# A graph network's second stage on one core: the row of places and the edge weights are read from a PSUM bank by the two wide one-hot operations

## The chip, the cores and the metric

The kernel runs on one core of one Trainium2 chip. The metric is the device time of one execution in microseconds (us); lower is better. The engines are named as in the profile: PE (TensorE's matmuls), PEld (its weight loads), DVE (VectorE), ACT (ScalarE), POOL (GpSimd) and SP (SyncE).

## The reference

Two layers work on 6250 nodes of 256 features and 106250 directed edges (50000 random pairs both ways and a loop per node, sorted by their target `dst`). Each layer adds a graph network and a linear attention to the node features, and then a mixture of experts. The change lies in the second layer, whose graph part gives each edge a weight by a softmax over the edges of one target, and whose experts are eight small networks of which each node takes two:

```
edge_index = jnp.stack([src, dst])
...
xn = _layernorm(x, axis=-1)
x = x + _L1_gnn_ref(xn, edge_index, ...) + _L1_mix_ref(xn[None], ...)[0]
x = x + _L1_ffn_ref(_layernorm(x, axis=-1)[None], ...)[0]
...
def _L1_gnn_ref(x, edge_index, W, b, mag_w, mag_b, attn_w):
    ...                                        # h: a vector per node
    scores = h_src @ a_s + h_tgt @ a_t
    mx = jnp.maximum(jax.ops.segment_max(scores, tgt, num_segments=N), -1000000000.0)
    ex = jnp.exp(scores - mx[tgt])
    se = jax.ops.segment_sum(ex, tgt, num_segments=N)
    attn_weights = ex / (se[tgt] + 1e-10)
    agg = jax.ops.segment_sum(h_src * attn_weights[:, None], tgt, num_segments=N)
    h_combined = h + agg
    ...                                        # tanh of its length, cut at a largest norm
def _moe(tokens, router_w, w1, b1, w2, b2):
    ...                                        # combine: shares of the best two experts
    for e in range(E):
        h = jax.nn.gelu(tokens @ w1[e] + b1[e], approximate=False)
        y = h @ w2[e] + b2[e]
        out = out + combine[:, e:e + 1] * y
```

## The kernel before

Nodes are cut into 50 tiles of 125 rows (T), and two tiles make a pair (25 pairs, `PAIRS`); u is 0 or 1 for the tile in its pair. The edges that end in a tile are held in a window of 18 columns (CH) of 128 edges. The program has two stages of this kind, one for each layer; the trace has the first in its first 2050 us and the second, the one that is changed, from about 2130 us to its end at 3512 us. A third block between them, behind a flag, is not run with this input.

For a tile t of the second stage:

- `gather_h` on POOL copies 18 columns of sender numbers (L1547) and issues 18 indirect DMAs (L1550), each of which fetches one row of `htab` for each of 128 edges into `ring[:, u]`. There is one such buffer for each u, so the gather for the next pair's tile u may begin when this pair's tile u has been summed (`c_agg`). POOL does nothing else in this stage; it takes the tiles in order, u = 0, 1, 0, 1.
- `edge_exp` on ACT (L1995) takes the exponential of a column of each gathered row into `hk[:, u]`: 18 numbers per partition.
- `one_hot` on DVE (L2083) compares `relw`, the place of each edge's target in the tile, with `iota`, the numbers 0 to 124: 18 x 125 = 2250 results per partition into `hot`. It needs nothing of the gather.
- `edge_weights` on DVE (L2091) multiplies `hot` by `hk`, again 2250 results per partition, into `big` (which the trace calls kT_all, since it lies in that tensor).
- `weighted_sums` on PE (L1903) multiplies `big` by `ring`, 18 matmuls (36 records in the trace), into PSUM bank u.

Then `combine`, `ball_norm`, ACT's `tanh`, `ball_scale` and `x3` on DVE, a transposition and the router's logits on PE, and `router` and `shares` on DVE make the input and the expert shares of a pair. Its eight experts follow: for expert e, `hidden` on PE (L1947), `gelu` on ACT (L2034), a second product on PE (L1966) and `add_expert` on DVE (L2212).

Each engine works through a `body(j, front, post, ahead)` written out by hand, once for each pair j, in a loop for j = 1 to 23 and written out for the first and the last two. A body does the experts of pair j, the front part of pair j + 1 and the edges of pair j + 2. On PE the order is: hidden 0 and 1, the expert shares turned (L1932), their biases (L1938), `weighted_sums(j+1, 1)`, then second product 0, hidden 2, `mixer` (L1912), product 1, hidden 3, product 2, hidden 4, product 3, hidden 5, `weighted_sums(j+2, 0)`, a transposition (L271), product 4 and so on. On ACT `edge_exp(j+2, 0)` and `tanh(j+1)` stand between gelu 2 and gelu 3, and `edge_exp(j+2, 1)` at the end. On DVE `one_hot(j+2, 0)` stands ahead of `combine(j+1)`, `edge_weights(j+2, 0)` after `ball_scale`, `one_hot(j+2, 1)` after `add_expert(3)`, and `edge_weights(j+2, 1)` between `add_expert` 6 and 7. An engine works in its order; a wait in front of one operation holds up all behind it.

Of the eight PSUM banks the second stage uses 0 and 1 (sums), 2 and 6 (hidden), 4 and 5 (second products) and 7 (the rest). Bank 3 is not used there.

Of the kernel before, what the change touches and what calls it, by code (L numbers as in the profile page):

```python
# [17 lines left out]
ALU = mybir.AluOpType  # L18
# [6 lines left out]
D = 256  # L25
KD = D // P
T = 125
# [3 lines left out]
CH = 18  # L31
# [21 lines left out]
def col(ap, n):  # L53

    return ap.unsqueeze(2).to_broadcast([ap.shape[0], ap.shape[1], n])


def mid(ap, n):

    return ap.unsqueeze(1).to_broadcast([ap.shape[0], n, ap.shape[1]])  # L60
# [16 lines left out]
def gps_kernel(nc, a, out):  # L77
    ctx = ExitStack()
    with ctx:
        def sb(name, shape, dt=F32):  # L80
            return ctx.enter_context(nc.sbuf_tensor(name, shape, dt))

        def sem(name):
            return ctx.enter_context(nc.semaphore(name))

        def again(semaphore):


            reused.append(semaphore)
            return semaphore  # L90
# [25 lines left out]
        hot = sb("hot", [P, 2, CH, T], F16)  # L116
        big = kT_all[:, 0:2 * CH * T].rearrange("p (u c d) -> p u c d", u=2, c=CH)
# [7 lines left out]
        iota = sb("iota", [P, T])  # L125
# [52 lines left out]
        ps = [ctx.enter_context(nc.psum_tensor(f"ps{i}", [P, 512], F32)) for i in range(8)]  # L178
# [77 lines left out]
        def wait(engine, semaphore, value):  # L256

            if not isinstance(value, int) or value > 0:
                engine.wait_ge(semaphore, value)
# [1236 lines left out]
        c_hot = again(b_hot)  # L1496
        c_xb = again(b_xb)
        c_E = again(b_lin)
        c_P = again(b_x1)
# [211 lines left out]
        hk = sb("hk", [P, 2, CH])  # L1711
# [141 lines left out]

        v_flat = v_all[:, :, :].rearrange("p t d -> p (t d)")
        xf1, x4, squared = (v_flat[:, n * 2 * D:(n + 1) * 2 * D].rearrange("p (u d) -> p u d", u=2)
                            for n in range(3))

        with nc.Block() as block:  # L1860
# [208 lines left out]
            def _(dve):  # L2069
# [10 lines left out]
                def one_hot(i, u):  # L2080
                    t = i * 2 + u
                    wait(dve, c_P, t - 1)
                    dve.tensor_tensor(hot[:, u, :, :], col(relw[:, bass.ds(t * CH, CH)], T),  # L2083
                                      mid(iota[:, :], CH), ALU.is_equal).then_inc(c_hot, 1)

                def edge_weights(i, u):
                    t = i * 2 + u
                    wait(dve, c_hot, t + 1)
                    wait(dve, c_E, t + 1)
                    wait(dve, c_agg, t - 1)  # L2090
                    dve.tensor_tensor(big[:, u, :, :], hot[:, u, :, :], col(hk[:, u, :], T), ALU.mult).then_inc(c_P, 1)  # L2091

                def combine(i):

# [105 lines left out]
                def add_expert(j, e):  # L2200
                    n = EX * j + e
                    wait(dve, c_Y, n + 1)
                    if e == 0:
                        wait(dve, c_wE, j + 1)
                        wait(dve, c_x3, 5 * (j + 1))
                    if e == EX - 1:
                        wait(dve, c_out, 16 * j)
                    source = xf1 if e == 0 else acc
                    target = x4 if e == EX - 1 else acc
                    for u in range(2):  # L2210
                        wait(dve, c_acc, 2 * n - 1 + u)
                        dve.scalar_tensor_tensor(target[:, u, :], bank2(4 + e % 2)[:, u, :], wE[:, u, e:e + 1],  # L2212
                                                 source[:, u, :], ALU.mult, ALU.add).then_inc(c_acc, 1)

                def body(j, front, post, ahead):
                    keep_weights(j)
                    add_input(j)
                    if ahead:
                        one_hot(j + 2, 0)
# [8 lines left out]
                    if ahead:  # L2228
                        edge_weights(j + 2, 0)
# [4 lines left out]
                    if ahead:  # L2234
                        one_hot(j + 2, 1)
# [7 lines left out]
                    if ahead:  # L2243
                        edge_weights(j + 2, 1)
                    add_expert(j, 7)

                one_hot(0, 0)
                edge_weights(0, 0)
                one_hot(0, 1)
                edge_weights(0, 1)  # L2250
# [34 lines left out]
```

## Time and profile before

| what | value |
|---|---|
| median of 3 runs | 3515.95 us (3513.97 to 3516.26) |
| the profiled execution | 3513.85 us, span 3511.7 us |
| mean granted TensorE clock | 0.945 of full speed |
| busy share of the span | PE 88%, PEld 73%, POOL 59%, DVE 57%, ACT 30% |

The span is the time from the first to the last instruction of the profiled execution; 2.15 us of its time lie outside of it. Busy shares are means over two stages and the set-up between them; what holds up the changed stage is read from views of that stretch alone. A DMA_INDIRECT on POOL is the time that POOL takes to issue one gather; the data land later.

### The profile page before, as it was taken

What the parts mean: (1) busy time and instruction counts of PE and PEld (TensorE: products, weight loads), DVE (VectorE), ACT (ScalarE), POOL (GpSimd) and SP (SyncE); (2) the same over time, 40 slices, a digit from 0 to 9 for tenths busy, and PEclk for the clock granted to TensorE, in tenths of its full rate; (3) what the DMA queues carried; (4) which work ended last, traced back from release to release, by engine and by line L of the source; (5) the groups of instructions that cost most, each with busy time, mean ns of one, the idle gap of its engine ahead of it and who ended that gap; (6) DMA issues with size and microseconds to landing.
All of it is one profiled execution on the core that took longest, in us unless ns stands there. A gap on an engine that the chain in (4) does not pass through costs nothing. (4 is left out here: it accounts for less than half of the span.)

```text
span 3511.7 us, 51296 instructions
## 1 busy us (share of the span) xinstructions
PE 3107.1 (88%) x14393; PEld 2547.9 (73%) x14393; DVE 2015.8 (57%) x5898; ACT 1059.1 (30%) x2171; POOL 2074.2 (59%) x2093
## 2 busy tenths in 40 slices
PE   1788459999999999999999966899999999999998
PEld 0344238788888888888888865777877877787787
DVE  2677546565655656565565334556556656566664
ACT  0455203333333333333333320232222222232222
POOL 0222466565665656566565033778777777878770
PEclk7899779999999999999999966999999999999999
DMA  4222433333333333333333032434434334344340
GB/s 147 65 70 70 119 93 110 101 109 103 106 114 98 109 98 113 103 107 111 96 111 96 15 117 66 113 102 112 108 106 112 107 107 114 106 108 112 102 112 12
DMA packets 221503, 349.69 MB, mean 100 GB/s; under 512 B 61646, under 2 KB 163480, under 8 KB 221461
## 3 DMA queue, kind: packets, MB, share of 16 engines
q0 software_dynamic: 86400, 236.97, 24.3%
q1 hardware_dynamic: 135061, 112.22, 10.9%
q8 instruction: 20, 0.33, 0.0%
q14 instruction: 22, 0.18, 0.0%
HBM read 297.80 MB, written 51.25 MB: 99 GB/s over the span
## 5 line engine op out<-in xcount | busy, mean ns | idle before, releaser
L1550 POOL DMA_INDIRECT ring<-htab,idx x900 | 1025.9, 1140 | 266.9 <-issue 263.3
L728 POOL DMA_INDIRECT ring<-xtab,idx x900 | 938.2, 1042 | 270.4 <-issue 270.4
L1257 ACT ACTIVATE h<-ps,bn 128x250 f32<-128x250 f32 x800 | 401.0, 555 | 931.3 <-PE ps L1062 746.5
L1903 PE MATMUL ps<-ring,kT_all 128*125 128x257 f32 x1800 | 432.7, 402 | 31.0 <-DVE kT_all L2091 31.0
L1966 PE MATMUL ps<-W,h 128*125 128x256 f32 x1600 | 393.8, 393 | 48.3 <-ACT h L2034 48.2
L1903 PEld LDWEIGHTS ps<-ring,kT_all 128*125 128x125 f32 x1800 | 356.9, 200 | 102.8 <-DVE kT_all L2091 41.1
L1062 PE MATMUL ps<-h,W 128*128 128x250 f32 x1600 | 372.6, 375 | 18.3 <-ACT h L1257 18.3
L1190 PE MATMUL ps<-Wo,h 128*125 128x256 f32 x1600 | 380.4, 381 | 3.7 <-ACT h L1257 1.2
L1062 PE MATMUL ps<-uT,W 128*128 128x250 f32 x1600 | 379.1, 379 | 1.8 <-ACT h L1257 1.8
L1966 PEld LDWEIGHTS ps<-W,h 128*125 128x125 f32 x1600 | 304.2, 194 | 102.0 <-ACT h L2034 57.3
L1947 PE MATMUL ps<-uT,W 128*128 128x250 f32 x1600 | 369.3, 376 | 0.0
L1062 PEld LDWEIGHTS ps<-h,W 128*128 128x128 f32 x1600 | 301.5, 190 | 58.5 <-issue 24.8
L1190 PEld LDWEIGHTS ps<-Wo,h 128*125 128x125 f32 x1600 | 297.9, 187 | 55.6 <-ACT h L1257 13.8
L1947 PEld LDWEIGHTS ps<-uT,W 128*128 128x128 f32 x1600 | 306.6, 192 | 38.1
L2034 ACT ACTIVATE h<-ps,cols 128x250 f32<-128x250 f32 x400 | 160.6, 467 | 555.9 <-PE ps L1947 555.2
L1062 PEld LDWEIGHTS ps<-uT,W 128*128 128x128 f32 x1600 | 295.2, 191 | 37.3 <-ACT h L1257 2.5
L1385 DVE SCALAR_TENSOR_TENSOR acc<-ps,wE,acc 125x256 f32<-125x256 f32 x300 | 131.3, 480 | 240.3 <-PE ps L1190 239.4
L1075 PE MATMUL ps<-ring,hot 128*125 128x512 f16 x900 | 208.4, 387 | 47.7 <-DVE hots L1312 36.9
L2212 DVE SCALAR_TENSOR_TENSOR acc<-ps,wE,acc 125x256 f32<-125x256 f32 x300 | 131.2, 478 | 150.6 <-PE ps L1966 148.9
L1312 DVE TENSOR_REDUCE hots<-hot 128x125 f16<-128x2250 f16 x50 | 216.4, 4329 | 1.7
L1075 PEld LDWEIGHTS ps<-ring,hot 128*125 128x125 f16 x900 | 124.2, 139 | 118.1 <-issue 47.1
L676 PE MATMUL ps<-W,xT 128*125 128x512 f32 x400 | 184.0, 603 | 10.8 <-DVE xT L611 10.8
(320 smaller groups left out, 3492.0 us busy)
## 6 DMA issues: line engine op xcount, KB each, us to landing
ring<-xtab,idx POOLq DMA_INDIRECT x900
ring<-htab,idx POOLq DMA_INDIRECT x900, 2.8
htab<-hrow SPq DMA_DIRECT2D x25, 252.0 KB
nslow_d<-zeros SPq DMA_DIRECT2D x25, 250.0 KB
xin<-in_x SPq DMA_DIRECT2D x50, 125.0 KB
xtab<-ring SPq DMA_DIRECT2D x50, 125.0 KB
xnT_d<-xT SPq DMA_DIRECT2D x50, 125.0 KB, 3.6
base<-nslow_d SPq DMA_DIRECT2D x25, 250.0 KB
```

Of the source, the lines that this page charges most:

```text
L676: last = pe.matmul(ps[2 * u + half][0:T, :], xTp[u][:, k, :], wkvT[:, k, 512 * half:512 * half + 512], start=(k == 0), stop=(k == KD - 1))
L728: pool.indirect_dma_start(ring16[:, u, c, 0:2 * D], None, xtab, bass.IndirectOffsetOnAxis(ap=idx[:, u, c:c + 1], axis=0)).then_inc(b_rows[ ...
L1062: last = pe.matmul(ps[bank][:, m * D:m * D + TP], w[:, e, k, m * P:m * P + P], rhs[:, k, :], start=(k == 0), stop=(k == KD - 1))
L1075: pe.matmul(ps[u][0:T, :], hot[:, u, c, :], ring16[:, u, c, 0:2 * D], start=(c == 0), stop=(c == CH - 1))
L1190: last = pe.matmul(ps[4 + e % 2][0:T, u * D:u * D + D], h2[:, k, u * T:u * T + T], Wo[:, e, k, :], start=(k == 0), stop=(k == KD - 1))
L1257: act.activation(target[:, m, :], ps[bank][:, m * D:m * D + TP], ACT.Relu, bias=bn[:, layer, 1, 2 * e + m:2 * e + m + 1], scale=bn[:, laye ...
L1312: dve.tensor_reduce(hots[:, u, :], hot[:, u, :, :].rearrange("p c d -> p d c"), AX, ALU.add)\
L1550: pool.indirect_dma_start(ring[:, u, c, :], None, htab, bass.IndirectOffsetOnAxis(ap=idx[:, u, c:c + 1], axis=0)).then_inc(c_rows[u], 16)
L1903: last = pe.matmul(ps[u][0:T, 0:D + 1], big[:, u, c, :], ring[:, u, c, 0:D + 1], start=(c == 0), stop=(c == CH - 1))
L1947: last = pe.matmul(ps[bank][:, m * D:m * D + TP], W1[:, e, k, m * P:m * P + P], uT[:, k, :], start=(k == 0), stop=(k == KD - 1))
L1966: last = pe.matmul(ps[4 + e % 2][0:T, u * D:u * D + D], src[:, k, u * T:u * T + T], W2[:, e, k, :], start=(k == 0), stop=(k == KD - 1))
L2034: act.activation(target[:, m, :], ps[bank][:, m * D:m * D + TP], ACT.Gelu, bias=b1c[:, 2 * e + m:2 * e + m + 1]).then_inc(c_g, 1)
```

## The change

The two wide operations of the second stage each get one operand from PSUM bank 3. Once, ahead of the stage, DVE copies `iota` into it. In `edge_weights` DVE first copies the 18 numbers of `hk[:, u]` into it, waits for that copy (a new semaphore `c_io`) and then multiplies. The first stage's `one_hot` is not touched. The other operands (`relw`, `hot`) and the results stay in SBUF.

```
+        c_io = sem("c_copied_to_psum")
+        iotap = ps[3][:, 0:T]
+        hkp = ps[3][:, D:D + 2 * CH].rearrange("p (u c) -> p u c", u=2)
...
                 def one_hot(i, u):
                     t = i * 2 + u
                     wait(dve, c_P, t - 1)
                     dve.tensor_tensor(hot[:, u, :, :], col(relw[:, bass.ds(t * CH, CH)], T),
-                                      mid(iota[:, :], CH), ALU.is_equal).then_inc(c_hot, 1)
+                                      mid(iotap, CH), ALU.is_equal).then_inc(c_hot, 1)

                 def edge_weights(i, u):
                     t = i * 2 + u
                     wait(dve, c_hot, t + 1)
                     wait(dve, c_E, t + 1)
                     wait(dve, c_agg, t - 1)
-                    dve.tensor_tensor(big[:, u, :, :], hot[:, u, :, :], col(hk[:, u, :], T), ALU.mult).then_inc(c_P, 1)
+                    dve.tensor_copy(hkp[:, u, :], hk[:, u, :]).then_inc(c_io, 1)
+                    wait(dve, c_io, t + 2)
+                    dve.tensor_tensor(big[:, u, :, :], hot[:, u, :, :], col(hkp[:, u, :], T), ALU.mult).then_inc(c_P, 1)
...
+                dve.tensor_copy(iotap, iota[:, :]).then_inc(c_io, 1)
+                dve.wait_ge(c_io, 1)
                 one_hot(0, 0)
```

On DVE nothing else moves. At the end of the loop's body, where the second tile's weights are made, its program read before (L2212 is `add_expert`, kT_all is `big`):

```order
L2185 TENSOR_TENSOR lg<-lg,sm 125x16
L259 REGISTER_ALU
L259 ISA
L2212 SCALAR_TENSOR_TENSOR acc<-ps,wE,acc 125x256 x2
L259 REGISTER_ALU
L2091 TENSOR_TENSOR kT_all<-hot,hk 128x2250
L259 REGISTER_ALU
L259 ISA
L2212 SCALAR_TENSOR_TENSOR v_all<-ps,wE,acc 125x256 x2
```

and now, with line numbers that are 3 to 5 higher:

```order
L2190 TENSOR_TENSOR lg<-lg,sm 125x16
L259 REGISTER_ALU
L259 ISA
L2217 SCALAR_TENSOR_TENSOR acc<-ps,wE,acc 125x256 x2
L2094 COPY ps<-hk 128x18
L259 REGISTER_ALU
L2096 TENSOR_TENSOR kT_all<-hot,ps 128x2250
L259 REGISTER_ALU
L259 ISA
L2217 SCALAR_TENSOR_TENSOR v_all<-ps,wE,acc 125x256 x2
```

The copy stands between `add_expert(6)` and the product, and the product waits for it.

`col` repeats each number 125 times in a row, and `mid` repeats the whole row of 125 numbers 18 times; both do it by a step of zero in the operand's access pattern, so PSUM holds 36 and 125 numbers per partition.

## Rows read from the trace of the kernel before

**Rows 1.** The page: the chain that ended last, shares of the span by engine.
```profile
PE 14%; POOL 14%; issue 6%; DVE 3%; ACT 2%; DMA 1%; POOLq 0%; ACTq 0%; DVEq 0%; SPq 0%
```

**Rows 2.** Groups of POOL instructions, 2207 to 3433 us (busy, mean | idle before).
```profile
L1550 POOL DMA_INDIRECT ring<-htab,idx x826 | 953.1, 1154 | 244.8 <-issue 241.1 <-PE ps L1903 3.7
```

**Rows 3.** POOL's timeline: the pair-1 tile-0 gather, its first copy and the next tile's.
```profile
2154.12 0.20 POOL L1547 COPY idx<-srcw 128x18 int32 x1 [42.05 <-PE ps L1903]
...
2177.18 0.21 POOL L1547 COPY idx<-srcw 128x18 int32 x1
```

**Rows 4.** POOL's timeline, 2795 to 2865 us: three of its gathers.
```profile
2799.77 2.83 POOL L1550 DMA_INDIRECT ring<-htab,idx  x1 [0.30 <-issue]
...
2819.72 2.89 POOL L1550 DMA_INDIRECT ring<-htab,idx  x1 [0.30 <-issue]
...
2839.78 0.95 POOL L1550 DMA_INDIRECT ring<-htab,idx  x1 [0.30 <-issue]
```

**Rows 5.** DVE's timeline in the same stretch (start, length, instruction).
```profile
2799.28 2.50 DVE L2083 TENSOR_TENSOR hot<-relw,iota 128x2250 f16<-128x2250 f32 x1
...
2819.29 2.50 DVE L2091 TENSOR_TENSOR kT_all<-hot,hk 128x2250 f32<-128x2250 f16 x1 [0.22 <-DVE sm L2133]
...
2839.41 0.88 DVE L2212 SCALAR_TENSOR_TENSOR acc<-ps,wE,acc 125x256 f32<-125x256 f32 x2 [1.54 <-PE ps L1966]
```

**Rows 6.** First stage's timelines of POOL and of DVE, 1505 to 1512 us.
```profile
1505.18 3.30 POOL L728 DMA_INDIRECT ring<-xtab,idx  x1 [0.30 <-issue]
1508.79 0.95 POOL L728 DMA_INDIRECT ring<-xtab,idx  x1 [0.31 <-issue]
...
1505.18 2.49 DVE L1307 TENSOR_TENSOR hot<-relw,iota 128x2250 f16<-128x2250 f32 x1
1507.70 4.33 DVE L1312 TENSOR_REDUCE hots<-hot 128x125 f16<-128x2250 f16 x1
```

**Rows 7.** Groups of DVE instructions by shape, 2050 to 3512 us.
```profile
L2091 DVE TENSOR_TENSOR kT_all<-hot,hk 128x2250 f32<-128x2250 f16 x50 | 125.0, 2500 | 27.1 <-ACT hk L1995 22.1 <-DVE sm L2133 4.9
...
L2097 DVE TENSOR_TENSOR tmp<-xin,late 125x512 f32<-125x512 f32 x25 | 17.1, 684 | 0.1
L2140 DVE TENSOR_TENSOR v_all<-tmp,ps 125x512 f32<-125x512 f32 x25 | 16.9, 675 | 0.0
...
L2198 DVE COPY wE<-lg 125x16 f32<-125x16 f32 x25 | 4.4, 174 | 1.0
```

**Rows 8.** Who waited for whom, 2207 to 3433 us (total, times, longest).
```profile
ACT L1995 <- DMA ring<-htab,idx: 127.0, 22, 7.8
...
PE ps L1966 <- ACT h L2034: 47.2, 21, 4.0
```

**Rows 9.** ACT's timeline, 2805 to 2825 us.
```profile
2808.61 0.83 ACT L2034 ACTIVATE h<-ps,cols 128x250 f32<-128x250 f32 x2 [11.07 <-PE ps L1947]
2815.97 1.28 ACT L1995 ACT_TABLE_LOAD   x1 [6.53 <-DMA ring<-htab,idx]
...
2817.70 1.28 ACT L2034 ACT_TABLE_LOAD   x1
```

**Rows 10.** PE's timeline: the first and last sums of tile 1 in the loop, and between.
```profile
2207.58 10.17 PE L1903 MATMUL ps<-ring,kT_all 128*125 128x257 f32 x36 [0.28 <-DVE kT_all L2091]
...
2819.88 3.44 PE L1966 MATMUL ps<-W,h 128*125 128x256 f32 x8 [2.74 <-ACT h L2034]
...
3114.90 8.08 PE L1903 MATMUL ps<-ring,kT_all 128*125 128x257 f32 x36 [1.14 <-DVE kT_all L2091]
3137.76 1.99 PE L1966 MATMUL ps<-W,h 128*125 128x256 f32 x8 [2.80 <-ACT h L2034]
...
3167.23 9.77 PE L1903 MATMUL ps<-ring,kT_all 128*125 128x257 f32 x36 [1.21 <-DVE kT_all L2091]
...
3433.33 1.20 PE L1903 MATMUL ps<-ring,kT_all 128*125 128x257 f32 x3 [1.14 <-DVE kT_all L2091]
```

**Rows 11.** Busy time by engine in a stretch, then granted clock, DMA share, GB/s.
```profile
2850.10:2853.50 3.40, 2.79 (x7) 2.21 (x8) 3.33 (x7) 1.16 (x4) 2.79 (x3) 0.51 0.22 61
```

More of the change, by code:

```diff
@@ L1849, in _ @@
                             last.then_inc(i_pe, 1)
+        c_io = sem("c_copied_to_psum")
+        iotap = ps[3][:, 0:T]
+        hkp = ps[3][:, D:D + 2 * CH].rearrange("p (u c) -> p u c", u=2)
         v_flat = v_all[:, :, :].rearrange("p t d -> p (t d)")
@@ L2083, in one_hot @@
                     dve.tensor_tensor(hot[:, u, :, :], col(relw[:, bass.ds(t * CH, CH)], T),
-                                      mid(iota[:, :], CH), ALU.is_equal).then_inc(c_hot, 1)
+                                      mid(iotap, CH), ALU.is_equal).then_inc(c_hot, 1)
                 def edge_weights(i, u):
@@ L2090, in edge_weights @@
                     wait(dve, c_agg, t - 1)
-                    dve.tensor_tensor(big[:, u, :, :], hot[:, u, :, :], col(hk[:, u, :], T), ALU.mult).then_inc(c_P, 1)
+                    dve.tensor_copy(hkp[:, u, :], hk[:, u, :]).then_inc(c_io, 1)
+                    wait(dve, c_io, t + 2)
+                    dve.tensor_tensor(big[:, u, :, :], hot[:, u, :, :], col(hkp[:, u, :], T), ALU.mult).then_inc(c_P, 1)
                 def combine(i):
@@ L2245, in body @@
                     add_expert(j, 7)
+                dve.tensor_copy(iotap, iota[:, :]).then_inc(c_io, 1)
+                dve.wait_ge(c_io, 1)
                 one_hot(0, 0)
```

## The prediction

> **What bounds the kernel now.** I first read the page's chain that ended last: POOL and PE have 14% of the span each, nothing else over 6% [rows 1]. A mean over two stages can't say which of them holds up the changed one, so I then read POOL's groups in the second stage's loop alone. There its 826 gathers take 953.1 us, the 244.8 us of idle time ahead of them are POOL's own issue time, and for PE's sums, whose buffers it refills, it waited only 3.7 us in all [rows 2]. Over these 1226 us POOL thus never stands still for another engine: it sets the pace. From the first sum of tile 1 in the loop to the last are 2207.58 to 3433.33 us, or 23 pairs of 53.29 us [rows 10].
>
> A gather takes 1154 ns there on average [rows 2], but that is a mean of two kinds. POOL's timeline shows a gather of 2.83 us that begins at 2799.77 and one of 2.89 at 2819.72, beside one of 0.95 [rows 4]. DVE's timeline beside it shows why: one of the wide operations runs from 2799.28 for 2.50 us, the other from 2819.29, and each long gather ends about 0.8 us after the wide one does [rows 4, 5]. A gather that meets a wide operation waits until that is over. The delay is the rest of the wide operation, up to about 1.9 us (2.83 - 0.95). Per pair there are four such operations.
>
> What a pair would cost POOL without it, the trace shows as well: the gather of pair 1's tile 0, beside which DVE ran no wide operation, takes from 2154.12 to the next tile's copy at 2177.18, so 23.06 us [rows 3], and a pair 46.1. So POOL now loses 53.3 - 46.1 = 7.2 us of each pair.
>
> Where this reaches PE: ACT's exponential waits for the gathered rows (22 times, 127.0 us), and the gelu behind it in ACT's order is late, so PE waits ahead of the product of expert 3 (21 times, 47.2 us) [rows 8]. In one body ACT is idle for 6.53 us, loads its table at 2815.97 and again at 2817.70 [rows 9], and PE's product begins at 2819.88 after 2.74 us of waiting [rows 10].
>
> **What the change does to the gathers.** It leaves the wide operations their place and one SBUF input each. Is it the second SBUF input that stops POOL? The first stage has a test: a gather that began with a two-input comparison at 1505.18 took 3.30 us, while a sum over 2250 numbers from one SBUF input, which ran 4.33 us from 1507.70, left gathers of 0.95 beside it [rows 6]. The length of a DVE operation is therefore not the cause. In the second stage a gather began at 2839.78 amid operations that read one tensor from PSUM and one from SBUF (from 2839.41, 0.88 us), and took 0.95 [rows 4, 5]. I take it that the wide operations no longer delay gathers, and POOL needs 46.1 us a pair.
>
> The Trainium skill speaks here on both sides, in one section ("SBUF — State Buffer", Who interferes with whom). It says that a DVE instruction with two SBUF inputs contends with GpSimd's reads, and it also infers that a two-tensor operation does not hold up descriptor generation, which would need the write side of the shared ports. By the second statement the long gathers would have another cause and the change would give nothing, 3514 us. The measured 2.83 beside 0.95 contradicts it.
>
> **What then bounds.** Not POOL at 46.1, but PE. Its own pace can be read off a pair in which only the stall is in the way: from the sum at 3114.90 (8.08 us, 36 records) to that at 3167.23 are 52.33 us, with 2.80 us of stall ahead of the product at 3137.76 [rows 10]. Without the stall that is 49.53. Is the stall gone entirely? Landing must come early enough. The product needs the gelu, which follows the exponential, `tanh` and two table loads, and the chain from landing to PE's start took 2819.88 - 2815.97 = 3.9 us [rows 9, 10]. PE would have been ready 2.74 us sooner, so the rows must come at least 2.8 us sooner. POOL's 7.2 us a pair give that by the second body at the latest, after which POOL is ahead and waits for buffers: 50.8 (below) - 46.1 = 4.7 us a pair. The first body's stall stays: one of 47.2/21 = 2.2 us.
>
> **The added copy.** It is new on DVE and no row shows a DVE copy into PSUM. The nearest is the copy of 16 numbers in SBUF, 174 ns; the far bound is 684 ns, the operation on 512 numbers from SBUF [rows 7]; below zero it can't go, since the product waits for it. I take 0.2 us, the small copy and a hand-over. It falls twice in a pair. For tile 0 it is hidden: PE reaches that sum without a wait, and tile 0's weights follow `ball_scale`, which comes earlier once the stall is gone. For tile 1 it is on PE's path: every sum of tile 1 begins after a wait for the weights, 1.14 us in the pair above [rows 10]. Behind the copy on DVE's queue stand only the product and `add_expert(7)`. So +0.2 us a pair; at the far bound +0.7. The copy of `iota` happens once and costs as little.
>
> **The wide operations themselves** now read a PSUM operand with a step of zero, which no row shows. With unit step a two-tensor operation on 512 numbers took 675 ns with one input in PSUM and 684 with both in SBUF [rows 7]: no difference. I take 2.50 us as before [rows 7]. The Trainium skill ("VectorE: DVE Perf Modes", the errata section's table) gives an operation from PSUM 62 cycles, about 65 ns by its clock figure, more than one from SBUF. By that, as an estimate, the one product a pair on PE's path would add 24 x 0.065 = 1.6 us to the time; by the row nothing.
>
> **The clock.** PE does not always run at 2.4 GHz: around the sum that begins at 2850.72, just after PE's wait, the granted clock was 0.51, its 1.2 GHz level [rows 11]. Of the 23 sums of tile 1 in the loop, 15 take 9.46 to 11.12 us, like that at 3167.23, and 8 take 8.08, like that at 3114.90 [rows 10]; the 15 lose 1.7 us each on average. That wait of PE stays, so I keep 15 of 23: 1.1 us a pair. Eight products after the stall are slow too, like 3.44 against 1.99 us [rows 10]; they go with the stall.
>
> **The sum.** A pair: 49.53 + 0.2 + 1.1 = 50.8 us against 53.29, so 2.45 saved, times 23 = 56 us. Less the first body's stall (2.2 us): 54. Against the profiled execution's 3513.85 us this gives 3460. Its time is 2.1 us under the median of the runs, which is less than I can tell; I leave it at 3460. The last two bodies (after 3433) have no gathers and stay as they are, and so does the first stage. Counted from the other side, stalls of 47.2 us and eight slow products of 1.45 (12 us) go, 23 copies (4.6) come and one stall stays (2.2): 52 us.
>
> **Rivals.**
> *The gathers stay as slow.* If another property of the wide operations (the write, or the other input) stops POOL, it still needs 53.3 us a pair, the copies hide behind it, and the time is 3514, within 0.2% (about 7 us, what a measurement of this kernel can tell from no change). For it: no row has a long operation with a PSUM input beside a gather, and the 0.95 at 2839.78 would have been delayed by half a microsecond at most. Against it: the sum of 4.33 us that delays nothing. 7%.
> *PSUM with a step of zero is slow*, the rival on the other side. The product for tile 1 is on PE's path, so each microsecond it gains in length costs 24 us. It decides at 54/24 = 2.3 us, when the product takes 4.8 in place of 2.50. At twice its length the time is about 3516, no change; at three times (7.5 us) 24 x 5.0 - 54 = 66 us more, 3580. The skill has such a rule of PSUM's 8-byte lines ("Advanced Engine Details and Errata", PSUM Cachelines), told there of matmuls. Against it: a repeated number stays in its line, and unit steps cost nothing [rows 7]. 2% about unchanged, 6% slower; 5% between 3485 and 3509, part of the gain lost.
> *PE is faster or slower than I take it.* With all 23 sums at full clock the gain grows by 15 x 1.7 = 26 us, to 3434; with all slow it shrinks by 8 x 1.7 = 14, to 3474; a copy of 0.68 adds 11 to that, 3485. These are the bounds of my own case.
>
> **How the numbers follow.** My forecast has 80%, nearly all between 3430 and 3485. The range 3430 to 3485 leaves out the three other cases (20%). Faster by over 0.2%: 80 + 5 = 85%. Within: 7 + 2 = 9%. Slower: 6%.
>
> **What would show it.** Right: gathers of the second stage near 0.95 us throughout (mean under 1.0 instead of 1154 ns), POOL waiting for PE's sums some 4 to 5 us a pair (about 100 us in all), ACT's wait for gathered rows and PE's wait for the gelu of expert 3 nearly gone, the wide operations at 2.5 us, a copy of about 0.2 us ahead of each product, and PE's wait ahead of tile 1's sum up from 1.14 to about 1.35 us. Wrong: gathers of 2.8 us beside the wide operations; wide operations of 5 us; or another wait of PE in the place of the stall, for tile 0's weights or the transposition, which I take as covered since ACT's and DVE's steps ahead of them hang on the same landing and come earlier with it.

## The result, and the profile after

| | before | after |
|---|---|---|
| median | 3516.11 us (4 runs, 3513.97 to 3517.09) | 3458.84 us (4 runs, 3456.96 to 3460.72) |
| ratio, 95% interval | | 0.9837 (0.9823 to 0.9851) |
| profiled execution | 3513.85 us, span 3511.7 | 3456.96 us, span 3454.8 |

The change saves 1.63%, 57 us. In the changed kernel `edge_weights` has its copy in L2094 and its product in L2096, `one_hot` is L2086, `weighted_sums` L1906, the hidden and second products of the experts L1950 and L1969, `gelu` L2037, and ACT's exponential of the gathered rows L1998.

The page's chain that ended last, the counterpart of [rows 1]; the second line is the same chain by line:

```profile
PE 29%; DVE 5%; issue 2%; POOL 1%; ACT 1%; DMA 0%; DVEq 0%; ACTq 0%; SPq 0%; POOLq 0%
PE ps L1906 12%; PE ps L1969 8%; PE ps L1950 7%; DVE kT_all L2096 2%; POOL ring L1550 1%; PE ps L1915 1%; ACT L2018 1%; PE ps L1928 1%; DVE acc L2217 0%; PE ps L271 0%; DVE lg L2172 0%; DVE lg L2173 0%; DVE sm L2171 0%; DVE sm L2174 0%; DMA xT<-xn2T_d 0%
```

POOL has gone from 14% of it to 1%, and PE from 14% to 29%. The groups of POOL in the loop, 2207 to 3380 us, against [rows 2]:

```profile
L1550 POOL DMA_INDIRECT ring<-htab,idx x823 | 782.7, 951 | 251.1 <-issue 250.5 <-PE ps L1906 0.6
L1547 POOL COPY idx<-srcw 128x18 int32 x45 | 8.9, 199 | 98.4 <-PE ps L1906 98.4
```

A gather takes 951 ns in place of 1154, and POOL now waits 98.4 us for PE's sums, where it waited 3.7 before. POOL's timeline, and DVE's beside it, against [rows 4, 5]:

```profile
2820.88 0.95 POOL L1550 DMA_INDIRECT ring<-htab,idx  x1 [0.30 <-issue]
2822.13 0.95 POOL L1550 DMA_INDIRECT ring<-htab,idx  x1 [0.30 <-issue]
2827.82 0.20 POOL L1547 COPY idx<-srcw 128x18 int32 x1 [4.75 <-PE ps L1906]
...
2837.42 0.95 POOL L1550 DMA_INDIRECT ring<-htab,idx  x1 [0.30 <-issue]
2838.67 0.95 POOL L1550 DMA_INDIRECT ring<-htab,idx  x1 [0.30 <-issue]
```

```profile
2820.09 2.49 DVE L2086 TENSOR_TENSOR hot<-relw,ps 128x2250 f16<-128x2250 f32 x1
2837.02 0.18 DVE L2094 COPY ps<-hk 128x18 f32<-128x18 f32 x1 [0.22 <-DVE sm L2138]
2837.23 2.50 DVE L2096 TENSOR_TENSOR kT_all<-hot,ps 128x2250 f32<-128x2250 f16 x1
```

Two gathers begin inside each wide operation, and each takes 0.95 us; before, one gather waited out the rest of it. Then POOL stands still for 4.75 us until PE has emptied a buffer. The groups of DVE by shape (2050 to 3455 us), the comparison of the kernel before, which [rows 7] leave out, and who waited for whom (2207 to 3380 us), against [rows 7, 8]:

```profile
L2096 DVE TENSOR_TENSOR kT_all<-hot,ps 128x2250 f32<-128x2250 f16 x50 | 124.9, 2499 | 1.7
L2086 DVE TENSOR_TENSOR hot<-relw,ps 128x2250 f16<-128x2250 f32 x50 | 124.5, 2489 | 0.0
```

```profile
L2083 DVE TENSOR_TENSOR hot<-relw,iota 128x2250 f16<-128x2250 f32 x50 | 124.7, 2494 | 1.9 <-PEq L1716 1.9
```

```profile
POOL idx L1547 <- PE ps L1906: 98.4, 41, 4.7
...
PE ps L1906 <- DVE kT_all L2096: 31.3, 23, 1.6
...
ACT L1998 <- DMA ring<-htab,idx: 3.5, 1, 3.5
...
PE ps L1969 <- ACT h L2037: 1.0, 1, 1.0
```

The wide operations cost what they cost before (2499 against 2500 ns and 2489 against 2494), though they read PSUM with a step of zero. ACT's wait for gathered rows fell from 127.0 to 3.5 us, and PE's wait for the gelu of expert 3 from 47.2 us in 21 pairs to 1.0 in one. PE's timeline at the sums, against [rows 10]:

```profile
2205.29 9.55 PE L1906 MATMUL ps<-ring,kT_all 128*125 128x257 f32 x36 [0.49 <-DVE kT_all L2096]
...
2868.98 8.08 PE L1906 MATMUL ps<-ring,kT_all 128*125 128x257 f32 x36 [1.36 <-DVE kT_all L2096]
...
2918.38 6.87 PE L1906 MATMUL ps<-ring,kT_all 128*125 128x257 f32 x23 [1.35 <-DVE kT_all L2096]
...
3378.12 9.77 PE L1906 MATMUL ps<-ring,kT_all 128*125 128x257 f32 x36 [1.36 <-DVE kT_all L2096]
```

23 pairs from 2205.29 to 3378.12 are 50.99 us each, against 53.29.

### The profile page after: what moved, and what is told of

Same layout as the page of the kernel before. It is cut to its first block and busy times, and to the rows that moved or that the text cites. A ratio compares the mean times of both kernels' runs of the same rounds, so it can differ in the third digit from the quotient of the medians.

```text
span 3454.8 us, 51369 instructions
## 1 busy us (share of the span) xinstructions
PE 3094.5 (90%) x14393; PEld 2543.9 (74%) x14393; DVE 2019.3 (58%) x5949; ACT 1064.7 (31%) x2171; POOL 1913.9 (55%) x2093
## 5 line engine op out<-in xcount | busy, mean ns | idle before, releaser
L728 POOL DMA_INDIRECT ring<-xtab,idx x900 | 947.7, 1053 | 270.5 <-issue 270.1
L1550 POOL DMA_INDIRECT ring<-htab,idx x900 | 855.9, 951 | 274.2 <-issue 273.6
L1906 PE MATMUL ps<-ring,kT_all 128*125 128x257 f32 x1800 | 441.7, 408 | 35.9 <-DVE kT_all L2096 35.9
L1906 PEld LDWEIGHTS ps<-ring,kT_all 128*125 128x125 f32 x1800 | 362.9, 203 | 110.8 <-DVE kT_all L2096 46.1
L1969 PE MATMUL ps<-W,h 128*125 128x256 f32 x1600 | 377.2, 381 | 2.0 <-ACT h L2037 2.0
L1950 PE MATMUL ps<-uT,W 128*128 128x250 f32 x1600 | 367.1, 374 | 0.0
L2037 ACT ACTIVATE h<-ps,cols 128x250 f32<-128x250 f32 x400 | 163.1, 467 | 605.2 <-PE ps L1950 604.8
L1950 PEld LDWEIGHTS ps<-uT,W 128*128 128x128 f32 x1600 | 304.1, 190 | 36.9
L1969 PEld LDWEIGHTS ps<-W,h 128*125 128x125 f32 x1600 | 296.4, 188 | 45.0 <-ACT h L2037 2.8
```

The lines of the kernel that those rows point to most:

```text
L728: pool.indirect_dma_start(ring16[:, u, c, 0:2 * D], None, xtab, bass.IndirectOffsetOnAxis(ap=idx[:, u, c:c + 1], axis=0)).then_inc(b_rows[ ...
L1550: pool.indirect_dma_start(ring[:, u, c, :], None, htab, bass.IndirectOffsetOnAxis(ap=idx[:, u, c:c + 1], axis=0)).then_inc(c_rows[u], 16)
L1906: last = pe.matmul(ps[u][0:T, 0:D + 1], big[:, u, c, :], ring[:, u, c, 0:D + 1], start=(c == 0), stop=(c == CH - 1))
L1950: last = pe.matmul(ps[bank][:, m * D:m * D + TP], W1[:, e, k, m * P:m * P + P], uT[:, k, :], start=(k == 0), stop=(k == KD - 1))
L1969: last = pe.matmul(ps[4 + e % 2][0:T, u * D:u * D + D], src[:, k, u * T:u * T + T], W2[:, e, k, :], start=(k == 0), stop=(k == KD - 1))
L2037: act.activation(target[:, m, :], ps[bank][:, m * D:m * D + TP], ACT.Gelu, bias=b1c[:, 2 * e + m:2 * e + m + 1]).then_inc(c_g, 1)
```

## The experiments

Each ran beside the kernel before on the same chip; the ratio is to that kernel's runs. The first four change one thing in the changed kernel and ask what it is in the wide operations that held up the gathers.

**The copies in SBUF.**

```
-        iotap = ps[3][:, 0:T]
-        hkp = ps[3][:, D:D + 2 * CH].rearrange("p (u c) -> p u c", u=2)
+        iotap = zeros[:, P:P + T]
+        hkp = zeros[:, D:D + 2 * CH].rearrange("p (u c) -> p u c", u=2)
```

> The copies, the new semaphore and the wait stay as in the change, but the copies lie in SBUF (a free part of the tensor zeros), so that both wide operations read two SBUF inputs again. Theory (a second SBUF input is what stops POOL's gathers): gathers of about 2.8 us beside the wide operations are back, mean near 1.15 us, POOL waits for PE next to nothing, 3514 to 3520 us. Rival (the new order of DVE's operations, the copies and the wait, moved the wide operations off the gathers): gathers stay near 0.95 us, about 3459 us.

Measured: 3522.65 us, ratio 1.0021 (1.0012 to 1.0031). POOL's groups in the loop, and POOL's and DVE's timelines:

```profile
L1550 POOL DMA_INDIRECT ring<-htab,idx x793 | 918.4, 1158 | 235.0 <-issue 233.2 <-PE ps L1906 1.8
L1547 POOL COPY idx<-srcw 128x18 int32 x44 | 9.2, 209 | 0.2
```

```profile
2800.43 2.83 POOL L1550 DMA_INDIRECT ring<-htab,idx  x1 [0.30 <-issue]
2821.46 3.18 POOL L1550 DMA_INDIRECT ring<-htab,idx  x1 [0.30 <-issue]
...
2799.94 2.50 DVE L2086 TENSOR_TENSOR hot<-relw,zeros 128x2250 f16<-128x2250 f32 x1
2821.32 2.50 DVE L2096 TENSOR_TENSOR kT_all<-hot,zeros 128x2250 f32<-128x2250 f16 x1
```

The long gathers are back, and with them the old time. The program's order, the copies and the wait are those of the change; only the memory of one input differs. So it was not a shift of DVE's operations against POOL's. The time is 0.21% or 7 us over that of before, a little more than I expected; the gathers' mean is 4 ns longer, which is 0.14 us a pair or 3.5 us in all, and the other half I did not trace.

**PSUM as the first input.**

```
-                    dve.tensor_tensor(hot[:, u, :, :], col(relw[:, bass.ds(t * CH, CH)], T),
-                                      mid(iotap, CH), ALU.is_equal).then_inc(c_hot, 1)
+                    dve.tensor_tensor(hot[:, u, :, :], mid(iotap, CH),
+                                      col(relw[:, bass.ds(t * CH, CH)], T), ALU.is_equal).then_inc(c_hot, 1)
...
-                    dve.tensor_tensor(big[:, u, :, :], hot[:, u, :, :], col(hkp[:, u, :], T), ALU.mult).then_inc(c_P, 1)
+                    dve.tensor_tensor(big[:, u, :, :], col(hkp[:, u, :], T), hot[:, u, :, :], ALU.mult).then_inc(c_P, 1)
```

> As the change, with the two inputs of both wide operations exchanged (both operations are symmetric): PSUM is the first input, SBUF the second. Theory (the number of SBUF inputs decides): gathers 0.95 us, 3459 us as with the change. Rival (what stops POOL is the second input's way into DVE, whichever memory the first is in): gathers of 2.8 us again, about 3514 us.

Measured: 3458.73 us, ratio 0.9834 (0.9816 to 0.9852), the change's time. POOL's groups:

```profile
L1550 POOL DMA_INDIRECT ring<-htab,idx x825 | 783.9, 950 | 251.8 <-issue 251.8
L1547 POOL COPY idx<-srcw 128x18 int32 x45 | 8.9, 198 | 100.2 <-PE ps L1906 100.2
```

It does not matter which of the two inputs is in PSUM. The count of SBUF inputs decides.

**Only the comparison, and only the product.** In the first, `edge_weights` is that of before; in the second, `one_hot` is.

```
-                    dve.tensor_copy(hkp[:, u, :], hk[:, u, :]).then_inc(c_io, 1)
-                    wait(dve, c_io, t + 2)
-                    dve.tensor_tensor(big[:, u, :, :], hot[:, u, :, :], col(hkp[:, u, :], T), ALU.mult).then_inc(c_P, 1)
+                    dve.tensor_tensor(big[:, u, :, :], hot[:, u, :, :], col(hk[:, u, :], T), ALU.mult).then_inc(c_P, 1)
```

> Only the comparison reads PSUM; the product reads hot and hk from SBUF as before, without the copy. Theory: each operation stops gathers by itself. Gathers beside the product are 2 to 2.9 us, those beside the comparison 0.95; the product's delays were some 3.2 us of a pair's 7.2, so POOL needs 46.1 + 3.2 = 49.3 us a pair, a little under PE's 50.9 without the copy: 3450 to 3465 us, as fast as the change or up to 5 us faster, and POOL waits for PE 1 to 2 us a pair. Rival (half of the delays gives half of the gain): 3487 us.

```
-                                      mid(iotap, CH), ALU.is_equal).then_inc(c_hot, 1)
+                                      mid(iota[:, :], CH), ALU.is_equal).then_inc(c_hot, 1)
```

> Only the product reads PSUM (with its copy); the comparison reads relw and iota from SBUF as before. Theory: gathers beside the comparison stay near 2.8 us (4.1 us a pair), POOL needs 46.1 + 4.1 = 50.2 us a pair against PE's 51.1: 3458 to 3475 us, POOL waits for PE up to 1 us a pair. Rival (half of the delays gives half of the gain): 3487 us.

Measured: 3455.15 us, ratio 0.9823 (0.9805 to 0.9842), and 3464.72 us, ratio 0.9853 (0.9835 to 0.987). POOL's groups of the first, then of the second:

```profile
L1550 POOL DMA_INDIRECT ring<-htab,idx x828 | 871.2, 1052 | 247.6 <-issue 246.1 <-PE ps L1906 1.5
L1547 POOL COPY idx<-srcw 128x18 int32 x45 | 9.2, 204 | 17.1 <-PE ps L1906 17.0
```

```profile
L1550 POOL DMA_INDIRECT ring<-htab,idx x827 | 860.1, 1040 | 248.4 <-issue 247.7 <-PE ps L1906 0.6
L1547 POOL COPY idx<-srcw 128x18 int32 x45 | 9.2, 204 | 35.1 <-PE ps L1906 35.0
```

Each operation holds up gathers by itself: about half of the excess over 950 ns is left in each. Yet each half alone gives nearly the whole gain, since POOL, with 17.0 or 35.0 us to spare in the loop, is already off the pace. The half without a copy is as fast as the whole change, within the intervals. My sizes of the halves were close but the wrong way round (POOL has less to spare without the comparison's delays, 17.0 us or 0.7 a pair where I expected 1 to 2, than without the product's, 35.0 or 1.5 a pair where I expected up to 1).

The trace of the kernel before holds the same contrast in two operations that the change does not touch. Three of POOL's gathers, and DVE's operation beside each:

```profile
2608.06 0.95 POOL L1550 DMA_INDIRECT ring<-htab,idx  x1 [0.30 <-issue]
...
2877.20 0.95 POOL L1550 DMA_INDIRECT ring<-htab,idx  x1 [0.30 <-issue]
...
2904.57 1.32 POOL L1550 DMA_INDIRECT ring<-htab,idx  x1 [0.30 <-issue]
```

```profile
2608.05 2.55 DVE L2091 TENSOR_TENSOR kT_all<-hot,hk 128x2250 f32<-128x2250 f16 x1 [0.22 <-DVE sm L2133]
...
2876.78 0.67 DVE L2140 TENSOR_TENSOR v_all<-tmp,ps 125x512 f32<-125x512 f32 x1
...
2904.37 0.69 DVE L2190 TENSOR_TENSOR v_all<-v_all,xn 125x512 f32<-125x512 f32 x1
```

The short operation with two SBUF inputs (L2190) also holds up the gather that begins inside it, to 1.32 us, and does so in 22 pairs; the one of the same shape with a PSUM input (L2140) leaves its gather at 0.95 (0.49 us of the first were left when its gather began, 0.25 of the second). And a gather that began 0.01 us after a wide product did, at 2608.06, took 0.95 as well, while one that began 0.28 us after another took 3.04. So here it counts whether a gather begins inside the operation, and not whether the two overlap; since a gather of the first stage that began with the comparison took 3.30 [rows 6], where the line lies stays open.

The other five ask what sets the pace after the change: if it is PE, a shorter path of PE must pay, and pay only after the change.

**The second tile's weights ahead of add_expert(6).**

```
-                    add_expert(j, 6)
                     if ahead:
                         edge_weights(j + 2, 1)
+                    add_expert(j, 6)
                     add_expert(j, 7)
```

> The change, and the second tile's copy and product stand ahead of add_expert(6) on DVE instead of behind it. Theory (with the gathers freed, PE is the bound, and its wait for the second tile's weights is part of its path): the product is ready 0.87 us sooner in each pair, PE's wait ahead of the sum shrinks from 1.55 to about 0.7 us, 23 x 0.87 = 20 us less: about 3439 us; if the shorter wait also keeps the clock up in each of the 22 sums that now take 9.77 us, 1.7 us more each, down to 3402. Rival (POOL still sets the pace): 3459 us.

Measured: 3421.75 us, ratio 0.973 (0.9714 to 0.9746), 37 us under the change. PE's timeline:

```profile
2207.03 9.69 PE L1906 MATMUL ps<-ring,kT_all 128*125 128x257 f32 x36 [0.49 <-DVE kT_all L2096]
...
3048.49 8.08 PE L1906 MATMUL ps<-ring,kT_all 128*125 128x257 f32 x36 [0.48 <-DVE kT_all L2096]
...
3195.76 9.77 PE L1906 MATMUL ps<-ring,kT_all 128*125 128x257 f32 x36 [0.48 <-DVE kT_all L2096]
...
3344.72 8.08 PE L1906 MATMUL ps<-ring,kT_all 128*125 128x257 f32 x36 [0.48 <-DVE kT_all L2096]
```

PE's wait went from 1.36 to 0.48 us, 0.88 in each of 23 pairs or 20 us. With it the number of slow sums fell: of the 23 that begin a pair, 11 now take 8.08 us, where with the change 2 did. Nine times 1.69 us is 15 us, and 20 + 15 = 35 us is what the loop of the profiled execution lost, 23 x 50.99 - (3344.72 - 2207.03) = 35.1 us. The medians differ by 37.

**The second tile's weights ahead of shares.**

```
-                    if front:
-                        shares(j + 1)
-                    add_expert(j, 6)
                     if ahead:
                         edge_weights(j + 2, 1)
+                    if front:
+                        shares(j + 1)
+                    add_expert(j, 6)
                     add_expert(j, 7)
...
+                    if ahead:
+                        edge_exp(j + 2, 1)
                     if front:
                         router_exp(j + 1)
                         hand_on(j + 1)
-                    if ahead:
-                        edge_exp(j + 2, 1)
```

> The change, and the second tile's exponential stands ahead of the router's exponential on ACT, its copy and product ahead of shares on DVE, in the 3.1 us in which DVE waits for the router's exponential. Theory (PE is the bound): PE's wait of 1.55 us ahead of the second tile's sum is gone, 23 x 1.55 = 36 us less: about 3423 us; with the clock at full in those sums too, 22 x 1.7 = 37 us less again, 3386. Rival (POOL still sets the pace): 3459 us.

Measured: 3514.02 us, ratio 0.9994 (0.9984 to 1.0003): the change's whole gain is lost, and my expectation of 3386 to 3423 with it. ACT's, DVE's and PE's timelines tell why:

```profile
2832.71 0.83 ACT L2037 ACTIVATE h<-ps,cols 128x250 f32<-128x250 f32 x2 [3.46 <-PE ps L1950]
2833.55 1.28 ACT L1998 ACT_TABLE_LOAD   x1
2834.85 0.33 ACT L1998 ACTIVATE hk<-ring,gx 128x18 f32<-128x18 f32 x1
...
2835.47 2.50 DVE L2096 TENSOR_TENSOR kT_all<-hot,ps 128x2250 f32<-128x2250 f16 x1
...
2842.23 0.38 PE L1935 MATMUL ps<-ident,lg 125*8 125x125 f32 x2 [2.67 <-DVE lg L2190]
...
2845.05 10.33 PE L1906 MATMUL ps<-ring,kT_all 128*125 128x257 f32 x36
```

The exponential still stands behind gelu 7 and a table load, so the product begins at 2835.47 and not in the pause I had meant for it. It pushes `shares` back, and PE waits 2.67 us for those instead of 1.36 for the product. The sum after that is slow for longer too (10.33 us, for 9.77 and 8.08). Between the first and the last of these sums PE is idle for 23 us more than with the change, and busy for 29 us more (1159.24 for 1130.27), which is the 52 us that this stretch grew. POOL is not the cause: it waits 143.5 us for PE here. That the time comes out at that of before is chance.

**The same two orders with both operations on SBUF**, in the kernel before.

> The kernel before, with both wide operations on SBUF, and the same new order as in the run that puts the second tile's weights ahead of shares. Theory (before the change POOL sets the pace with 53.3 us a pair, and what PE saves does not count): 3510 to 3520 us. Rival (PE's path, with the wait for the weights on it, set the pace before as well): 36 us less, about 3480 us.

> The kernel before, both wide operations on SBUF, with the second tile's product ahead of add_expert(6) as in the run that came to 3421.75 us. Theory (POOL with 53.3 us a pair sets the pace before the change): PE's wait ahead of the second tile's sum shrinks to about 0.5 us, its wait for the gelu of expert 3 grows by as much, and the time stays at 3510 to 3519 us. Rival (the order alone brought the 37 us of that run): about 3478 us.

Measured: 3515.0 us, ratio 1.0001 (0.9992 to 1.0011), and 3510.1 us, ratio 0.9986 (0.9976 to 0.9996). In the second, PE's wait for the weights shrank as it did above. From who waited for whom, 2207 to 3433 us, first in the kernel before (for expert 3's product see [rows 8]), then in this run:

```profile
PE ps L1903 <- DVE kT_all L2091: 26.1, 23, 1.4
```

```profile
PE ps L1966 <- ACT h L2034: 51.3, 23, 4.7
...
PE ps L1903 <- DVE kT_all L2091: 9.6, 24, 0.6
```

Of the 16.5 us that PE waits less for the weights, 4.1 come back ahead of expert 3 (51.3 for 47.2), not all of it as I had expected; for most of the rest PE's matmuls take 9.9 us longer (1151.16 us busy between the first and the last sum, for 1141.30). POOL, whose gathers never wait for PE here, holds the pair at 53.14 us. The order that is worth 37 us after the change is worth 5 before it.

The first of the two says less than I meant it to. That order makes PE's own path (3429.84 - 2204.67) / 23 = 53.27 us a pair long after the change, as long as POOL's of before, so its 3515.0 us does not tell the two apart.

**The comparison alone from PSUM, in the better order.**

> Only the comparison reads PSUM, without the copy, and the product (two SBUF inputs) stands ahead of add_expert(6). Theory: POOL needs about 49.3 us a pair, which is as much as PE needs in this order (49.4): the two meet, and the product's delays to the gathers begin to count: 3420 to 3440 us, POOL waiting for PE next to nothing. Rival (once POOL is off the pace for the most part, the second operation's delays never count): 4 to 5 us below the run with both in PSUM, 3417 us.

Measured: 3423.56 us, ratio 0.9739 (0.9721 to 0.9756). The time does not tell the two expectations apart, since the run with both in PSUM came to 3421.75 and the intervals overlap. POOL's groups (2207 to 3340 us) do; below them those of the run with both in PSUM:

```profile
L1547 POOL COPY idx<-srcw 128x18 int32 x45 | 9.6, 213 | 0.1
```

```profile
L1547 POOL COPY idx<-srcw 128x18 int32 x45 | 9.0, 201 | 66.6 <-PE ps L1906 66.6
```

With one operation still on SBUF POOL no longer waits ahead of a tile's copy: it needs as long as PE, and the two meet at (3347.01 - 2209.56) / 23 = 49.45 us a pair between the first and the last of its sums. I take it that a further saving on PE would be lost there; no run tries it. With both in PSUM POOL keeps 66.6 us in hand.

## Why the prediction was right

It said 3460 us (3430 to 3485); measured were 3458.84. The mechanism came out as forecast. That the number fits to about 1 us is in part luck: two terms of the pair were off in opposite ways, as shown below.

- **POOL sets the pace, and the wide operations make its gathers long.** Right, with one thing more: a fifth operation of the pair, the short L2190 with two SBUF inputs, held up gathers too (1.32 us). The gathers' mean fell to 951 ns where under 1000 was forecast, POOL's wait for PE came to 98.4 us where about 100 was, and the run with the copies in SBUF undid both with the same program order.
- **The second SBUF input is the reason.** Right, and shown from three sides: the memory alone changed (3522.65), the inputs exchanged (3458.73), one operation at a time. The Trainium skill states it so ("SBUF — State Buffer", Who interferes with whom): a DVE instruction with two SBUF inputs contends with a GpSimd instruction that reads SBUF, one with at most one, outside its two-port modes, does not. The runs agree, with 1158 ns and 951 ns. They don't bear out its inference in the same section that a two-tensor operation does not hold up descriptor generation, if issuing an indirect DMA counts as that: 2.83 us beside 0.95. Which part of a gather's issue is held up was not tried.
- **PSUM with a step of zero costs DVE nothing.** Right: 2499 and 2489 ns against 2500 and 2494. The 65 ns that, as the prediction estimated, the Trainium skill's errata table ("VectorE: DVE Perf Modes") would add do not appear. The prediction's price of a slow PSUM operand had a slip: with the product at twice its length, 24 x 2.5 - 54 = 6 us more than 3514 is 3520 and not 3516; nothing hangs on it.
- **The copy costs 0.2 us on PE's path.** Right: 0.17 to 0.18 us, and PE's wait grew from 1.14 to 1.36.
- **PE is the bound behind POOL.** Right: the better order pays 37 us after the change and 5 before it.
- **A pair takes 50.8 us.** Right in the sum (50.99), by two terms that were off in opposite ways. The pair at full clock was taken as 49.53 + 0.2 = 49.73; the one from 2868.98 to 2918.38 measured 49.40, so 0.33 x 23 = 7.6 us more gained. I take it that PE loses a little more by a stall than its wait shows; no run tests it. The clock was taken as slow in 15 of 23 sums, 1.1 us a pair; 21 of the 23 were slow, at 9.77 against 8.08 us, so 21 x 1.69 = 35.5 us and not 25.7. That is 9.8 us less gained: the share of slow sums did not stay as it was, and why it rose is open.
- **The ends.** The first body's stall was put at 2.2 us and measured 0.97. Counted from the other side, the prediction has eight slow products behind the stalls; the trace of before has nine (3.35 to 3.77 us), the first body's among them. Ahead of the loop, where I counted no gain, the first sum came 2.3 us sooner (2205.29 for 2207.58), and the end after the last sum took 1.7 us less (3454.8 - 3378.1 = 76.7 for 3511.7 - 3433.3 = 78.4).

Together: 23 x (53.29 - 50.99) = 52.9 in the loop, 2.3 ahead of it and 1.7 behind it are 56.9 us, the difference of the two profiled executions.

## What to carry to other kernels

When POOL issues gathers and never waits, look at the lengths of single gathers and not at their mean: if some take two or three times the others, see what DVE runs beside the long ones. A long DVE operation with two SBUF inputs is then paid for on POOL, and one small repeated input moved to a free PSUM bank takes that away; here the wide operations took no longer for it, and the copy took 0.18 us. Once the bound has moved, look again at what waits on the new one: here one line of order gave 37 us more, and 5 us in the kernel before.

## What was not expected of the hardware

With POOL out of the way, PE's slow stretches moved rather than went: the slow products behind the stalls are gone, and of the 23 sums that begin a pair 21 are slow, where 15 were. Busy time by engine of the changed kernel, then PE's granted clock, at the start of a slow sum, of a quick one, and in the stretch before the quick one:

```profile
3224.80:3228.20 3.40, 3.35 (x9) 2.72 (x10) 3.33 (x6) 0.38 (x2) 2.49 (x4) 0.60 0.45 120
2869.00:2872.40 3.40, 3.40 (x16) 2.95 (x17) 3.33 (x6) 0.30 (x1) 2.49 (x4) 1.00 0.44 116
2854.00:2868.00 14.00, 13.17 (x66) 11.05 (x64) 7.14 (x29) 5.77 (x11) 10.57 (x12) 1.00 0.40 108
```

After the same 1.36 us of waiting, one sum ran for most of these 3.4 us at the 1.2 GHz level (0.60 of full speed on average) and took 9.77 us, the other at 2.4 GHz and took 8.08. With the change, 21 of the 23 sums behind a wait of 1.26 to 1.58 us were slow; in the better order, with waits of 0.47 to 0.71 us, 12 of 24. With the change the wait was thus paid about twice, once as the wait and again as 21 x 1.69 / 23 = 1.5 us a pair of slower matmuls behind it. But the length of the wait alone does not decide: in the kernel before with the same better order, where PE waited 0.28 to 0.58 us, 17 of 24 were slow. What decides in a single pair stays open.
